# Expert layers of a mixed attention, expert and RWKV kernel: the first layer's weights as stationary operand, its result produced transposed

## What was changed

The first layer is computed with a 128x128 block of `w1` as the stationary operand and the transposed tokens streaming, four blocks for `a` and four for `g`; `up` then holds the hidden features on the partitions, which is the layout of `hgT`. The four transposes of `hg` and ScalarE's copy of their result are gone. Each slot's weights are first copied from `w1s` to one of two fixed buffers `w1c`, the `a` half by ScalarE and the `g` half by VectorE, each with a register of its own for the expert's number. The second layer now runs one slot behind the first instead of two, between the `a` and the `g` products, and the order on VectorE is: copy of the transposed tokens, scaling of y, product of silu(a) with g, weight copy.

```diff
@@ -1009,16 +1009,16 @@
         ctx.callback(nc.clear_and_free_semaphores, sems)
 
         up = ctx.enter_context(nc.psum_tensor(f"{name}_up", [P, 2, 2, FFN], F32))
-        hid_ps = ctx.enter_context(nc.psum_tensor(f"{name}_hid_ps", [P, KF, P], F32))
         xT_ps = ctx.enter_context(nc.psum_tensor(f"{name}_xT_ps", [P, 512], F32))
         y_ps = ctx.enter_context(nc.psum_tensor(f"{name}_y_ps", [P, 2, 512], F32))
         xt, xT = sb("xt", [P, R, ROW]), sb("xTs", [P, R, P])
-        sa, hg, hgT, yo = sb("sa", [P, Q, FFN]), sb("hg", [P, Q, FFN]), sb("hgT", [P, Q, KF, P]), sb("yo", [P, R, P])
+        sa, hgT, yo = sb("sa", [P, Q, FFN]), sb("hgT", [P, Q, KF, P]), sb("yo", [P, R, P])
+        w1c = sb("w1c", [P, 2, 2, FFN])
         loaded = [sem(f"tile_loaded{u}") for u in range(R)]
         stored = [sem(f"tile_stored{u}") for u in range(R)]
-        tr_s, xT_s, a_s, g_s, silu_s, hg_s, hgtr_s, hgT_s, y_s, yo_s, pe_go, pool_go = (sem(n) for n in (
-            "x_transposed", "xT_ready", "a_psum", "g_psum", "silu_done", "hidden_ready", "hidden_transposed",
-            "hiddenT_ready", "y_psum", "y_ready", "pe_goes", "pool_goes"))
+        wa_s, wg_s, tr_s, xT_s, a_s, g_s, silu_s, hg_s, y_s, yo_s, pe_go, pool_go = (sem(n) for n in (
+            "a_weights", "g_weights", "x_transposed", "xT_ready", "a_psum", "g_psum", "silu_done", "hidden_ready", "y_psum", "y_ready", "pe_goes",
+            "pool_goes"))
         block = ctx.enter_context(nc.Block())
 
         def uses(s):
@@ -1047,39 +1047,63 @@
 
         @block.scalar
         def _(act):
-            for s in range(SLOTS + 1):
-                if s < SLOTS:
-                    act.wait_ge(a_s, s + 1)
-                    if s >= Q:
-                        act.wait_ge(hg_s, s - Q + 1)
-                    nc.scalar.activation(sa[:, s % Q, :], up[:, s % 2, 0, :], ACT.Silu).then_inc(silu_s, 1)
-                if s >= 1:
-                    act.wait_ge(hgtr_s, s)
-                    if s > Q:
-                        act.wait_ge(y_s, s - Q)
-                    nc.scalar.activation(hgT[:, (s - 1) % Q], hid_ps[:], ACT.Copy).then_inc(hgT_s, 1)
+            number = [act.alloc_register(f"{name}_a_expert{u}") for u in range(2)]
+
+            def weights(s):
+                act.reg_load(number[s % 2], expert[0:1, s:s + 1])
+                e = act.snap(number[s % 2], min_val=0, max_val=E - 1)
+                if s >= 2:
+                    act.wait_ge(a_s, s - 1)
+                nc.scalar.activation(w1c[:, s % 2, 0, :], w1s[:, bass.ds(e, 1)].rearrange("p e a n -> p (e a) n")[:, 0, :],
+                                     ACT.Copy).then_inc(wa_s, 1)
+
+            weights(0)
+            weights(1)
+            for s in range(SLOTS):
+                act.wait_ge(a_s, s + 1)
+                if s >= Q:
+                    act.wait_ge(hg_s, s - Q + 1)
+                nc.scalar.activation(sa[:, s % Q, :], up[:, s % 2, 0, :], ACT.Silu).then_inc(silu_s, 1)
+                if s + 2 < SLOTS:
+                    weights(s + 2)
 
         @block.vector
         def _(dve):
+            def scaled(v):
+                dve.wait_ge(y_s, v + 1)
+                if v >= R:
+                    dve.wait_ge(stored[v % R], uses(v - R))
+                nc.vector.tensor_scalar(yo[:, v % R, :], y_ps[:, v % 2, 0:P], xt[:, v % R, P:P + 1], None, ALU.mult)\
+                    .then_inc(yo_s, 1)
+
+            number = [dve.alloc_register(f"{name}_g_expert{u}") for u in range(2)]
+
+            def weights(s):
+                dve.reg_load(number[s % 2], expert[0:1, s:s + 1])
+                e = dve.snap(number[s % 2], min_val=0, max_val=E - 1)
+                if s >= 2:
+                    dve.wait_ge(g_s, s - 1)
+                nc.vector.tensor_copy(w1c[:, s % 2, 1, :], w1s[:, bass.ds(e, 1)].rearrange("p e a n -> p (e a) n")[:, 1, :])                    .then_inc(wg_s, 1)
+
+            weights(0)
+            weights(1)
             dve.wait_ge(tr_s, 1)
             nc.vector.tensor_copy(xT[:, 0, :], xT_ps[:, 0:P]).then_inc(xT_s, 1)
-            for s in range(SLOTS + 2):
-                if s < SLOTS:
-                    dve.wait_ge(g_s, s + 1)
-                    dve.wait_ge(silu_s, s + 1)
-                    if s >= Q:
-                        dve.wait_ge(hgtr_s, s - Q + 1)
-                    nc.vector.tensor_tensor(hg[:, s % Q, :], up[:, s % 2, 1, :], sa[:, s % Q, :], ALU.mult).then_inc(hg_s, 1)
+            for s in range(SLOTS):
                 if s + 1 < SLOTS:
                     dve.wait_ge(tr_s, s + 2)
                     nc.vector.tensor_copy(xT[:, (s + 1) % R, :], xT_ps[:, 0:P]).then_inc(xT_s, 1)
-                if s >= 2:
-                    v = s - 2
-                    dve.wait_ge(y_s, v + 1)
-                    if v >= R:
-                        dve.wait_ge(stored[v % R], uses(v - R))
-                    nc.vector.tensor_scalar(yo[:, v % R, :], y_ps[:, v % 2, 0:P], xt[:, v % R, P:P + 1], None, ALU.mult)\
-                        .then_inc(yo_s, 1)
+                if s >= 1:
+                    scaled(s - 1)
+                dve.wait_ge(g_s, s + 1)
+                dve.wait_ge(silu_s, s + 1)
+                if s >= Q:
+                    dve.wait_ge(y_s, s - Q + 1)
+                nc.vector.tensor_tensor(hgT[:, s % Q].rearrange("p k n -> p (k n)"), up[:, s % 2, 1, :], sa[:, s % Q, :],
+                                        ALU.mult).then_inc(hg_s, 1)
+                if s + 2 < SLOTS:
+                    weights(s + 2)
+            scaled(SLOTS - 1)
 
         @block.tensor
         def _(pe):
@@ -1088,47 +1112,47 @@
             def transpose_x(s):
                 return nc.tensor.transpose(xT_ps[:, 0:P], xt[:, s % R, 0:P], ident[:])
 
-            def slices(w, s, lo):
-                e = pe.snap(number[s % R], min_val=0, max_val=E - 1)
-                return [w[:, bass.ds(e, 1)].rearrange("p a k n -> p (a k) n")[:, k, :] for k in lo]
+            def expert_of(s):
+                return pe.snap(number[s % R], min_val=0, max_val=E - 1)
+
+            def first_layer(s, a):
+                for k in range(KF):
+                    mm = nc.tensor.matmul(up[:, s % 2, a, P * k:P * k + P], w1c[:, s % 2, a, P * k:P * k + P], xT[:, s % R, :],
+                                          start=True, stop=True)
+                return mm
+
+            def second_layer(s):
+                w = w2s[:, bass.ds(expert_of(s), 1)].rearrange("p e k n -> p (e k) n")
+                pe.wait_ge(hg_s, s + 1)
+                if s >= 2:
+                    pe.wait_ge(yo_s, s - 1)
+                pe.sem_inc(pe_go, 1)
+                for k in range(KF):
+                    mm = nc.tensor.matmul(y_ps[:, s % 2, 0:P], hgT[:, s % Q, k, :], w[:, k, :], start=k == 0,
+                                          stop=k == KF - 1)
+                mm.then_inc(y_s, 1)
 
             pe.reg_load(number[0], expert[0:1, 0:1])
             pe.wait_ge(loaded[0], 16)
             transpose_x(0).then_inc(tr_s, 1)
-            for s in range(SLOTS + 2):
-                if s < SLOTS:
-                    wa, wg = slices(w1s, s, (0, 1))
-                    pe.wait_ge(xT_s, s + 1)
-                    if s >= 2:
-                        pe.wait_ge(hg_s, s - 1)
-                        pe.sem_inc(pe_go, 1)
-                    nc.tensor.matmul(up[:, s % 2, 0, :], xT[:, s % R, :], wa, start=True, stop=True).then_inc(a_s, 1)
-                if 1 <= s <= SLOTS:
-                    pe.wait_ge(hg_s, s)
-                    if s >= 2:
-                        pe.wait_ge(hgT_s, s - 1)
+            for s in range(SLOTS):
+                pe.wait_ge(xT_s, s + 1)
+                pe.wait_ge(wa_s, s + 1)
+                pe.sem_inc(pe_go, 1)
+                if s >= 2:
+                    pe.wait_ge(hg_s, s - 1)
                     pe.sem_inc(pe_go, 1)
-                    for k in range(KF):
-                        tr = nc.tensor.transpose(hid_ps[:, k, :], hg[:, (s - 1) % Q, P * k:P * k + P], ident[:])
-                    tr.then_inc(hgtr_s, 1)
-                if s < SLOTS:
-                    nc.tensor.matmul(up[:, s % 2, 1, :], xT[:, s % R, :], wg, start=True, stop=True).then_inc(g_s, 1)
+                first_layer(s, 0).then_inc(a_s, 1)
                 if s + 1 < SLOTS:
                     pe.reg_load(number[(s + 1) % R], expert[0:1, s + 1:s + 2])
                     pe.wait_ge(loaded[(s + 1) % R], uses(s + 1))
-                    pe.wait_ge(xT_s, s + 1)
                     pe.sem_inc(pe_go, 1)
                     transpose_x(s + 1).then_inc(tr_s, 1)
-                if s >= 2:
-                    wd = slices(w2s, s - 2, range(KF))
-                    pe.wait_ge(hgT_s, s - 1)
-                    if s >= 4:
-                        pe.wait_ge(yo_s, s - 3)
-                    pe.sem_inc(pe_go, 1)
-                    for k in range(KF):
-                        mm = nc.tensor.matmul(y_ps[:, s % 2, 0:P], hgT[:, (s - 2) % Q, k, :], wd[k], start=k == 0,
```

(7 more changed lines are left out.)

## What the kernel has to compute

```python
def _L0_ffn_ref(hidden_states, router_w, router_b, w1, w2):   # w1 [8,128,1024], w2 [8,512,128]
    x = hidden_states.reshape(-1, d)                          # 4096 tokens x 128
    logits = x @ router_w + router_b
    route = jax.nn.softmax(logits, axis=1)
    max_prob = jnp.max(route, axis=1, keepdims=True)
    max_ind = jnp.argmax(route, axis=1)
    out = jnp.zeros_like(x)
    for e in range(num_experts):                              # 8 experts, one per token
        h = x @ w1[e]
        a, g = jnp.split(h, 2, axis=1)                        # 512 columns each
        y = jax.nn.silu(a) * g @ w2[e]
        out = jnp.where((max_ind == e)[:, None], y, out)
    out = out * max_prob

x = x + _L0_attn_a_ref(_layernorm(x, axis=-1), ...)
x = x + _L0_ffn_ref(_layernorm(x, axis=-1), ...)
x = x + _L0_attn_b_ref(_layernorm(x, axis=-1), ...)
x = x + _L0_ffn_ref(_layernorm(x, axis=-1), ...)
```

## Baseline

| what | before |
|---|---|
| device time, median of 3 (lowest to highest) | 968.46 us (967.05 to 969.14) |
| time of the profiled execution | 964.51 us |
| its span | 962.7 us |
| PE busy over the span | 729.9 us (76%) |
| DVE, ACT, POOL busy | 465.1, 405.6, 402.2 us |
| PE busy, first expert stage, 550 to 600 us | 46.97 of 50 us |
| DVE, ACT, POOL busy there | 17.34, 14.36, 26.75 us |
| granted TensorE clock there and from 820 to 900 us | 1.00 |

### Profiler output for the unedited kernel

How to read it: one execution, slowest core, us unless ns; L and a number is a source line. 1 busy time by engine, 2 the same in 40 slices (tenths; PEclk the granted TensorE clock), 3 DMA queues, 4 the chain that set the end, 5 groups by cost and what they waited for, 6 DMA issues and landing times. The chain is left out here.

```text
span 962.7 us, 21872 instructions
## 1 busy us (share of the span) xinstructions
PE 729.9 (76%) x8419; PEld 440.1 (46%) x8419; DVE 465.1 (48%) x1030; ACT 405.6 (42%) x577; POOL 402.2 (42%) x654
## 2 busy tenths in 40 slices
PE   4089888988888999946389999807984638999980
PEld 2034444544444555546155566503443615556650
DVE  6964444545454535165633333315997563333332
ACT  1057667666666777811123323205661112332320
POOL 3664333333333343430235555417974023555540
PEclk9679999999999999975599999957996559999995
DMA  4784343543444420045411111130000141111116
GB/s 128 170 199 137 86 118 72 151 104 87 91 123 112 98 56 7 3 132 169 64 26 37 36 39 37 31 99 1 1 0 2 34 67 26 37 37 39 36 32 175
DMA packets 66244, 69.75 MB, mean 72 GB/s; under 512 B 11552, under 2 KB 60320, under 8 KB 63840
## 3 DMA queue, kind: packets, MB, share of 16 engines
q1 hardware_dynamic: 59856, 57.81, 24.5%
q0 software_dynamic: 4992, 10.27, 4.3%
q10 hardware_dynamic: 1296, 0.27, 0.1%
HBM read 37.61 MB, written 30.70 MB: 71 GB/s over the span
## 5 line engine op out<-in xcount | busy, mean ns | idle before, releaser
L449 ACT ACTIVATE prob<-scores 128x768 f32<-128x768 f32 (+1 forms) x192 | 164.8, 884 | 69.8 <-PE scores L590 68.8
L397 POOL TENSOR_SCALAR_AFFINE_SELECT prob<-prob 128x256 f32<-128x256 f32 x256 | 104.0, 422 | 212.0 <-ACT prob L449 210.2
L1072 DVE TENSOR_TENSOR ffn_hg<-ffn_up,ffn_sa 128x512 f32<-128x512 f32 x78 | 53.9, 691 | 182.8 <-PE ffn_up L1115 182.8
L639 PE MATMUL acc<-prob,vpad 128*32 128x64 f32 (+4 forms) x3072 | 127.9, 295 | 10.6 <-issue 9.6
L1055 ACT ACTIVATE ffn_sa<-ffn_up 128x512 f32<-128x512 f32 x78 | 46.6, 597 | 205.9 <-PE ffn_up L1105 205.9
L1042 POOL DMA_INDIRECT y_dram<-ffn_yo,tokens x78 | 76.8, 985 | 127.0 <-DVE ffn_yo L1081 125.2
L1031 POOL DMA_INDIRECT ffn_xt<-ffn_xn_dram,tokens x78 | 75.7, 971 | 97.2 <-SPq L997 74.1
L560 DVE TENSOR_REDUCE mx<-scores 128x8 f32<-128x1024 f32 x64 | 77.9, 1222 | 65.8 <-PE scores L620 65.3
L1105 PE MATMUL ffn_up<-w1s,ffn_xTs 128*128 x156 | 89.3, 655 | 20.5 <-issue 15.6
L590 PE MATMUL scores<-qs,k2s 48*128 48x256 bf16 (+3 forms) x512 | 69.1, 308 | 29.6 <-DMA ks<-parts_dram 22.1
L1129 PEld LDWEIGHTS ffn_y_ps<-w2s,ffn_hgT 128*128 128x128 f32 x624 | 76.0, 192 | 22.1 <-issue 22.1
(11 more groups left out here) (225 smaller groups left out, 1144.8 us busy)
## 6 DMA issues: line engine op xcount, KB each, us to landing
parts_dram<-parts SPq DMA_DIRECT2D x144, 128.0 KB, 1.9
k2s<-parts_dram SPq DMA_DIRECT2D x16, 384.0 KB, 4.7
qs<-parts_dram SPq DMA_DIRECT2D x16, 384.0 KB, 4.6
ks<-parts_dram SPq DMA_DIRECT2D x16, 384.0 KB, 4.6
ffn_xn_dram<-xn SPq DMA_DIRECT2D x8, 516.0 KB, 9.5
w1s<-in_L_ffn_w_dram SPq DMA_DIRECT2D x8, 512.0 KB, 8.3
w2s<-in_L_ffn_w_dram SPq DMA_DIRECT2D x8, 256.0 KB, 8.1
yg<-y_dram SPq DMA_DIRECT2D x8, 256.0 KB, 5.6
```

Of the source, the lines that this page charges most:

```text
L397: sel = nc.gpsimd.affine_select(out=m, in_=m, compare_op=ALU.is_ge, fill=0.0, base=0, pattern=[[0, 2], [1, P]], channel_multiplier=-1)
L449: nc.scalar.activation(prob[:, n % RP, a, :].rearrange("p (h n) -> p h n", h=2)[:, :, 0:w], ps.rearrange("p (h n) -> p h n", h=2)[:, :, 0: ...
L639: mm = nc.tensor.matmul(acc[32 * g:32 * g + 32, j // 2, col:col + width], vpad[u][:, w, 4 * g + j, :], prob[:, n % RP, a, at[hh]:at[hh] + ...
```

## On the chip

The edit saved 4.6% of the run time.

| what | before | after |
|---|---|---|
| device time, median (lowest to highest) | 968.8 us (967.05 to 974.73) | 925.9 us (922.6 to 930.97) |
| ratio of after to before, 95% interval | | 0.9542 [0.9503, 0.9581] |
| time of the profiled execution, its span | 964.51, 962.7 us | 930.97, 929.2 us |
| first expert stage, first token transpose to the end of the last y | 476.65 to 622.77, 146.1 us | 485.85 to 609.35, 123.5 us |
| second expert stage | 789.25 to 935.61, 146.4 us | 778.17 to 902.17, 124.0 us |

A forecast was written before the change was run, and what follows sets the result against it. TensorE was taken to bound the expert stages at 3.63 us a slot; 2.8 us streaming plus 0.55 us gaps gave 3.35, saving 22 us over 78 slots plus some 1.5 us per stage end: 945 us, range 926 to 969.

The forecast's parts named there:

- TensorE sets the pace: In the expert stages TensorE was taken as the limit: 3.63 us a slot, about 283 us over 78 slots.
- The gap of 0.47 us ahead of `a`: TensorE's idle time before `a`, put at 0.3 to 0.4 us; cause either the token copy's wait or instructions ahead of `a`.
- the issue work: Instructions ahead of `a` on TensorE, such as waits and register loads, offered as one cause of the 0.3 to 0.4 us gap.
- leaves the path: The copy of the transposed tokens moves ahead of the `hg` product on VectorE; no separate gain was given.
- The streaming work, 2.8 us a slot: TensorE's passes in a slot after the change: transposes' 0.44 us gone, `a` and `g` costing about the same, 2.8 us together.
- The gaps, 0.55 us a slot: Waits and register loads on TensorE that 128-column passes of 0.11 us hardly hide, at four places: 0.55 us a slot.
- The ends of the stages: A pipeline one slot shorter was to save some 1.5 us at the end of each expert stage.
- The way to a slower kernel, four exposed places, 3.75 us a slot and 975 us: Four TensorE places each expose today's one gap, 0.9 us and more in all: 3.75 us a slot, 975 us; slower: 0.15.
- The weight copies are free: Two weight copies, on ScalarE and VectorE, about 592 ns each; both engines were busy only a third of the stage.

## Review

### Why the prediction was right in direction and too small

**The main cause.** The kernel before was paced by a loop through VectorE, not by TensorE: `g` product, `hg` on VectorE, behind it the copy of the next slot's transposed tokens, next `a` product. The change cut that loop by moving the copy ahead, and shortened TensorE's work by the four transposes. A slot fell from 3.63 to 3.07 us, 0.56 us times 78 slots or 43.7 us, and the kernel from 968.8 to 925.9 us. Each part was run alone on the kernel before: the copy moved ahead, with all transposes kept, gave 932.65 us (3.16 us a slot), the transposes left out, with the old order, 936.4 us (3.20 us a slot; the kernels before measured beside them took 970.43 and 966.95 us). TensorE streamed 3.16 us a slot before (`a` and `g` 0.86 each, transposes 0.44, token transpose 0.11, y 0.89) and waited 0.47 us; after, it streams 2.79 us and waits 0.28 us, because a shorter loop through VectorE (`g`, `hgT` on VectorE, y, next `g`) now sets the 3.07 us. The account of a slot is

| us a slot | change |
|---|---|
| four transposes gone | -0.44 |
| `a` and `g` in 128-column passes, 1.79 against 1.72 us | +0.07 |
| gap behind the copy of the tokens | -0.47 |
| new gap, y waits for `hgT` | +0.28 |
| sum | -0.56 |

**TensorE sets the pace: wrong.** The prediction started from this; TensorE was indeed busy for 47 of 50 us by its records, which overlap and include the drain. The second slot of each stage of the kernel before has no y product and takes the same 3.63 us (482.20 to 485.83 and 795.04 to 798.67), with the copy of the tokens named as what ended the idle 1.11 us. A product that can be taken away without the period changing was not on the path. The record was there, at the head of the stage; only a steady slot had been read.

**The gap of 0.47 us ahead of `a`: left open, and it was the loop.** The prediction saw that the copy ended 0.29 us before `a` started, offered that wait or the issue work as causes, and priced the issue work. With only the copy moved ahead the gap went to zero (3.16 us a slot, 932.65 us). The prediction even said that the copy "leaves the path", which is what happened, but booked no gain for it. With the change kept and only the copy moved back the kernel took 1012.34 us (ratio to before 1.0495), because the loop then holds y as well, and the hole ahead of `a` is 1.2 us. "Issue" in the profile was the tail of a wait.

**The streaming work, 2.8 us a slot: right.** 16 passes of 128 columns took 1.79 us and y 0.89 us; with the token transpose that is 2.79 us, and with y put two slots behind the first layer a slot took exactly that. The Trainium skill says of TensorE's queue, in "TensorE: Matmul & The Clock Gate" under "Architectural detail: the array is 16× 32×32, not 1× 128×128", that it pulls weight loads ahead of matmuls in flight. The trace agrees: eight weight loads of 192 ns each fit into 0.9 us of passes, each starting 0.11 us ahead of its own pass while the pass before it streams. Exchanging the stationary and the streaming operand cost 0.07 us a slot.

**The gaps, 0.55 us a slot: the term that failed.** The prediction held that a pass of 0.11 us hides almost none of the waits and register loads, at four places. Three places (ahead of `a`, of the token transpose and of `g`) showed nothing at all, and the fourth, ahead of y, 0.28 us, and that was a wait for VectorE's `hgT`. That is 0.27 us a slot, or 21 us, too much, and it carries the miss. The ends of the stages gave 1.3 us (45.0 - 43.7) where 3 us were expected, which takes 1.7 us off. The prediction's own terms add up to a gain of 25 us, 943.5 us, and it put 945; with the two corrections they give about 44 us, where the stages in the trace gained 45.0 and the medians 42.9. Waits already satisfied and register loads cost nothing between passes of 0.112 us. With y moved one more slot back, so that `hgT` is always ready, no gap is left and the kernel takes 903.17 us.

Of the 0.28 us, about 0.17 is address work that starts only once the late semaphore has come: with a fixed address for `w2` and no register load a slot took 2.90 us and the kernel 907.52 us. The register load itself, 306 ns, runs later in the slot by the sequencer's records, while y streams.

**The way to a slower kernel, four exposed places, 3.75 us a slot and 975 us: refuted** by the same numbers. The real way to a slower kernel was the order on VectorE (1012.34 us), and it was not named.

**The weight copies are free: right.** They took 622 ns on ScalarE and 422 ns on VectorE, and the profile names neither as what TensorE waited for in a steady slot.

### What to carry to other kernels

Before pricing work on an engine that looks full, look for a slot at the head or tail of the pipeline where part of that work is missing: if the period is the same there, a loop through another engine sets it. In a strictly ordered engine, put the short operation that feeds the next tile ahead of the long one that has a slot of slack; here this alone was worth 38 us, where the transposes alone were worth 31 us and the whole change 43 us, and without it the same change was a loss of 5%. The single gains don't add up, because a cut loop leaves the next one in charge. Take the input of a product from one slot further back when the buffers allow it: with y two slots behind, the kernel after took another 22.7 us less.

### What the runs showed of the hardware that was not expected

- Semaphore waits that are already satisfied, register loads and dynamic addresses cost TensorE nothing even between passes of 0.112 us: a slot of 25 passes, with its register load, four address computations and all its semaphore waits, took its 2.79 us of streaming when y was two slots behind.
- What stands between a semaphore that comes late and the next weight load is exposed. From VectorE's end to the first weight load it was 0.29 us with an address computation in between (the kernel after), 0.11 us with a fixed address and one semaphore step, and 0.27 us with a fixed address and two semaphore steps (`a` in the kernel after with the copy put back behind the product). The profile marked the first of these "issue", though it is a wait's tail.
- A busy share of TensorE near 100% doesn't show that it streams without a gap. The kernel after was busy for 49.47 of 50 us and waited 0.28 of every 3.07 us; with the fixed address it was busy for 40.00 of 40 us at 2.90 us a slot, 0.11 us over the streaming.
- A 128x512 float32 copy within SBUF took VectorE 422 ns and ScalarE 622 ns.
